# Rows of two layers turned by VectorE blocks and a trip through device memory instead of by TensorE

## What was changed

For tiles 0 to 22 of `LAYER3A` and `LAYER3B`, TensorE's `turn` is gone. VectorE transposes `ROW` in 32 x 32 blocks into `ZT`. The loading engine writes `ZT` (128 KB) to device memory, waits until it has landed, and issues four reads, which put the blocks in their places in `HT`. `HTHI` and `HTLO` are cut from `HT`. The product `dense_a` of such a tile comes at the end of the tile after next, one tile later than before. Step 24 catches up: it has the product of tile 22 after low half 0 and that of tile 23 at its end, and tiles 23 to 25 are transposed by TensorE as before. In layers A and B the write and reads of tile t-3 follow the load of tile t. The steps of A and B unroll their first four tiles instead of two.

```diff
+        def spare(home, pitch, i):
+            return -(-(home + 4 * pitch * (T - 3)) // 32) * 32 + 4 * F * i
+        ZT = {LAYER3A: [at(f"ZTA{s}", [P, F], F32, spare(h_at, HC, s)) for s in range(2)],
+              LAYER3B: [at(f"ZTB{s}", [P, F], F32, spare(base, FP, s)) for s in range(2)]}
+        HT = {LAYER3A: [at(f"HTA{s}", [P, F], F32, spare(h_at, HC, 2 + s)) for s in range(2)],
+              LAYER3B: [at(f"HTB{s}", [P, F], F32, spare(hn_at, FP, s)) for s in range(2)]}
...
+        MOVED = (LAYER3A, LAYER3B)
+        ALL_BUT_LAST = T - 4
+        BY_SP = (0, 1, 2, 3)
+        def moves(groups):
+            return 16 * len(groups)
+        def by_dma(p, t):
+            return p in MOVED and (not isinstance(t, int) or t <= ALL_BUT_LAST)
+        def lagging(p, k):
+            return p in MOVED and k.before(T - 2)
+        def catching_up(p, k):
+            return p in MOVED and isinstance(k.t, int) and k.t == T - 2
+        def statically(p):
+            return UNFOLDED if p == LAYER0 or p in MOVED else 2
+        def move(issue, eng, p, k, groups, arrived):
+            eng.wait_ge(rt_done, T * p + k.t + 1)
+            away = adjf[k.s, :, F:2 * F]
+            issue(away, ZT[p][k.s][:, :]).then_inc(zt_out[p][k.s], 16)
+            eng.wait_ge(zt_out[p][k.s], 16 * (k.u + 1))
+            wide = C * B
+            for g in groups:
+                source = away[g * B:(g + 1) * B, :].rearrange("i (q w) -> q i w", w=wide)
+                issue(HT[p][k.s][:, g * wide:(g + 1) * wide], source).then_inc(arrived[p][k.s], 16)
+        def turned_row(p, k):
+            return HT[p][k.s][:, :].rearrange("p (g a i) -> p a g i", a=C, i=B)
+        def split_row(row):
+            return row[:, :].rearrange("p (a g i) -> p a g i", a=C, i=B)
...
-            for p in (LAYER2, LAYER3A, LAYER3B):
-                load_all(p, adjb)
+            load_all(LAYER2, adjb)
+            for p in MOVED:
+                for t in range(3):
+                    load(p, Tile(t // 2, t % 2), adjb)
+                load(p, Tile(1, 1), adjb)
+                move(sp.dma_start, sp, p, Tile(0, 0), BY_SP, ht_by_sp)
+                with sp.Fori(2, T // 2) as u:
+                    for s in range(2):
+                        load(p, Tile(u, s), adjb)
+                        move(sp.dma_start, sp, p, Tile(u - 2 + s, 1 - s), BY_SP, ht_by_sp)
...
+                if by_dma(p, k.t):
+                    act.wait_ge(ht_by_sp[p][k.s], moves(BY_SP) * (k.u + 1))
+                    act.wait_ge(dense_done, n)
+                    nc.scalar.activation(split_row(HTHI), turned_row(p, k), ACT.Copy).then_inc(hthi_ready, 1)
+                    return
...
+                    if lagging(p, k) or catching_up(p, k):
+                        before = k.prev().prev()
+                        if beyond(k.t - 2):
+                            next_high(p, before.prev())
+                        if catching_up(p, k):
+                            turned(p, before)
+                        hi(p, k.next(), 0)
+                        if lagging(p, k) and beyond(k.t - 1):
+                            turned(p, before)
+                        row(p, k.prev())
+                        if catching_up(p, k):
+                            next_high(p, before)
+                            turned(p, k.prev())
+                        hi(p, k.next(), 1)
+                        return
...
+            def transposed(p, k):
+                dve.wait_ge(row_ready, T * p + k.t + 1)
+                if beyond(k.t - 1):
+                    dve.wait_ge(htlo_ready, T * p + k.t - 1)
+                    dve.wait_ge(ht_by_sp[p][k.s], moves(BY_SP) * k.u)
+                nc.vector.transpose(ZT[p][k.s][:, :].rearrange("p (g a i) -> p g a i", a=C, i=B),
+                                    ROW[:, :].rearrange("p (a g i) -> p g a i", a=C, i=B)).then_inc(rt_done, 1)
...
+                if by_dma(p, k.t):
+                    nc.vector.tensor_tensor(split_row(HTLO), turned_row(p, k), split_row(HTHI).bitcast(F32),
+                                            ALU.subtract).then_inc(htlo_ready, 1)
+                    return
...
+                    if lagging(p, k) or catching_up(p, k):
+                        before = k.prev().prev()
+                        if beyond(k.t - 2):
+                            next_low(p, before.prev())
+                        if catching_up(p, k):
+                            turned(p, before)
+                        lo(p, k, 1)
+                        if catching_up(p, k):
+                            dense(p, before)
+                        scaled(p, k.prev())
+                        if lagging(p, k):
+                            transposed(p, k.prev())
+                            if beyond(k.t - 1):
+                                turned(p, before)
+                        lo(p, k.next(), 0)
+                        if catching_up(p, k):
+                            next_low(p, before)
+                            turned(p, k.prev())
+                            dense(p, k.prev())
+                        elif beyond(k.t - 1):
+                            dense(p, before)
+                        return
...
+                    if catching_up(p, k):
+                        dense_a(p, k.prev().prev())
...
-                    if beyond(k.t) and not into_layer1 and p != LAYER1:
+                    if beyond(k.t) and not into_layer1 and p != LAYER1 and not lagging(p, k):
                         turn(p, k.prev())
...
+                    elif lagging(p, k):
+                        if beyond(k.t - 1):
+                            dense_a(p, k.prev().prev())
                     elif p != LAYER0 and beyond(k.t):
                         dense_a(p, k.prev())
-                tiles(pe, step, first=UNFOLDED if p == LAYER0 else 2)
+                tiles(pe, step, first=statically(p))
 # ---- launch: one core ----
```

More of the change, by code:

```diff
@@ L35 @@
 UNFOLDED = 4
+B = 32
 K = 32
@@ L284, in build @@
         node_ready = sem("node_ready")
+        zt_out = {p: [sem(f"zt_out_{p}_{s}") for s in range(2)] for p in (LAYER3A, LAYER3B)}
+        ht_by_sp = {p: [sem(f"ht_by_sp_{p}_{s}") for s in range(2)] for p in (LAYER3A, LAYER3B)}
         dense_done, dense_kept = sem("dense_done"), sem("dense_kept")
@@ L990, in step @@
                             dense_1(p, Tile(k.u - 1, 0))
-                tiles(act, step)
+                tiles(act, step, first=statically(p) if p else 2)
             dense_1(LAYER3C, LAST)
@@ L1532, in step @@
                         first_weights()
-                tiles(dve, step, first=UNFOLDED if p == LAYER0 else 2)
+                tiles(dve, step, first=statically(p))
             dve.wait_ge(xl_in[LAST.s], 16 * (LAST.u + 1))
```

## What the kernel has to compute

```python
dinv = jnp.sum(adj, axis=-1) ** (-0.5)
A = adj * dinv[:, None] * dinv[None, :]
h1 = x @ W1 + b1
n1 = _layernorm(jax.nn.relu(A @ h1) + h1, g1, be1)
h2 = n1 @ W2 + b2
n2 = _layernorm(jax.nn.relu(A @ h2) + n1, g2, be2)
h3 = n2 @ W3 + b3
n3 = _layernorm(jax.nn.relu(A @ h3) + n2, g3, be3)
```

## Baseline

| | |
|---|---|
| median of 3 runs | 2222.53 us (2221.03 to 2223.65) |
| profiled execution | 2221.84 us, span 2220.0 us, mean granted clock 0.997 |
| busy share of the span | PE 100%, VectorE 76%, ScalarE 41%, GpSimd 14% |
| chain that ended last | PE 94% of the span |
| loading queue | 282.12 MB in 38.7% of the time of 16 DMA engines |
| VectorE before the small product's result, 1400 to 1900 us | waits 57.0 us, in 41 tiles |

### Its profile

How to read it: one execution, slowest core, us unless ns; L and a number is a source line. 1 busy time by engine, 2 the same in 40 slices (tenths; PEclk the granted TensorE clock), 3 DMA queues, 4 the chain that set the end, 5 groups by cost and what they waited for, 6 DMA issues and landing times.

```text
span 2220.0 us, 41129 instructions
## 1 busy us (share of the span) xinstructions
PE 2210.2 (100%) x12922; PEld 1931.1 (87%) x12922; DVE 1697.9 (76%) x3442; ACT 911.2 (41%) x1171; POOL 300.9 (14%) x358
## 2 busy tenths in 40 slices
PE   9999999999999999999999999999999999999999
PEld 7999998888888888888888888888888888888888
DVE  7988888999886666666677767777777777777777
ACT  6444448999810000000013444444444444443332
POOL 5100002555500000000000000000000000002222
PEclk9999999999999999999999999999999999999999
DMA  4544443555310000000103455555555555556664
GB/s 150 172 154 154 154 154 124 173 173 176 126 42 10 20 10 19 10 19 10 71 9 103 168 189 173 179 186 165 173 168 182 170 169 171 167 182 220 219 214 139
DMA packets 66175, 292.31 MB, mean 132 GB/s; under 512 B 7344, under 2 KB 24112, under 8 KB 66096
## 3 DMA queue, kind: packets, MB, share of 16 engines
q1 hardware_dynamic: 55952, 282.12, 38.7%
q10 hardware_dynamic: 10144, 9.31, 1.3%
HBM read 284.59 MB, written 6.82 MB: 131 GB/s over the span
## 4 chain that ended last, share of the span: by engine, by line
PE 94%; DVE 1%; issue 1%; ACT 1%; POOL 0%; DVEq 0%; POOLq 0%; ACTq 0%
PE bank L1583 35%; PE bank L1548 30%; PE bank L1594 21%; PE bank L1579 3%; PE bank L1580 3%; PE bank L1635 1%; ACT H L743 0%; DVE LO L1045 0%; PE bank L1664 0%; POOL RSTD L611 0%; PE bank L1666 0%; PE bank L1861 0%; PE bank L1817 0%; ACT RAW L639 0%; PE bank L1610 0%
## 5 line engine op out<-in xcount | busy, mean ns | idle before, releaser
L1583 PE MATMUL bank<-H,HI 128*128 128x512 f32 x2002 | 499.0, 399 | 0.0
L1548 PE MATMUL bank<-EHI,H 128*128 128x512 f32 x1560 | 488.3, 394 | 0.0
L1388 DVE SCALAR_TENSOR_TENSOR ACC<-bank,NODE,ACC 128x256 f32<-128x256 f32 x806 | 352.7, 479 | 176.2 <-PE bank L1548 161.7
L1583 PEld LDWEIGHTS bank<-H,HI 128*128 128x128 f32 x2002 | 366.3, 189 | 75.9
L611 POOL TENSOR_TENSOR RSTD<-VE,HALF 128x1 f32 (+1 forms) x130 | 129.8, 999 | 1770.7 <-DVE VE L1108 1764.9
L1594 PE MATMUL bank<-H,LO 128*128 128x256 f32 (+1 forms) x2704 | 358.6, 283 | 0.0
L1548 PEld LDWEIGHTS bank<-EHI,H 128*128 128x128 f32 x1560 | 293.1, 188 | 68.5
L1594 PEld LDWEIGHTS bank<-H,LO 128*128 128x128 f32 x2704 | 341.6, 189 | 9.4 <-DVE LO L1045 0.3
L650 ACT ACTIVATE HI<-RAW 128x1664 fp32r<-128x1664 f32 x156 | 248.3, 1593 | 195.5 <-PE bank L1583 136.2
L1583 PE MATMUL bank<-LOW_HIGH,HI 128*128 128x512 f32 x1326 | 324.8, 394 | 0.0
L1548 PE MATMUL bank<-ELO,H 128*128 128x512 f32 x780 | 306.9, 393 | 0.0
(11 more groups left out here) (200 smaller groups left out, 2672.7 us busy)
## 6 DMA issues: line engine op xcount, KB each, us to landing
RAW<-in_adjb SPq DMA_DIRECT2D x156, 832.0 KB, 4.5
RAWX<-in_adjb SPq DMA_DIRECT2D x52, 832.0 KB, 4.5
RAWY<-in_adjb SPq DMA_DIRECT2D x52, 832.0 KB, 4.7
RAWZ<-in_adjb SPq DMA_DIRECT2D x52, 832.0 KB, 4.5
EW<-in_e_w SPq DMA_DIRECT2D x15, 512.0 KB, 3.5
adj_top<-X ACTq DMA_DIRECT2D x26, 128.0 KB, 4.7
XL<-adj_top SPq DMA_DIRECT2D x26, 128.0 KB, 4.2
out<-XL ACTq DMA_DIRECT2D x26, 128.0 KB, 2.4
```

The costliest lines, as they stand in the source:

```text
L1388: nc.vector.scalar_tensor_tensor(out=ACC[:, t, :], in0=source, scalar=column(NODE[:, t, :], 2 * i + k), in1=ACC[:, t, :], op0=ALU.mult, op ...
L1548: mm = nc.tensor.matmul(psum, lhs(l, a), rhs(r, a), start=a == 0 and i == 0, stop=a == C - 1 and i == 2)
L1583: mm = nc.tensor.matmul(pacc[s][:, :], lhs, both_parts(p, b), start=begin, stop=end and j == HB - 1)
```

## On the chip

New time over old: 1.0025, so close to no change.

The changed kernel took 2227.14 us (median of 10 runs, 2225.41 to 2231.26), the kernel before 2221.56 us beside it (2220.55 to 2226.77). The ratio is 1.0025, 95% interval 1.0015 to 1.0035: slower by 5.6 us. The profiled execution has a span of 2225.4 us against 2220.0 us.

What follows compares the result with a forecast made beforehand. The prediction took TensorE to bound the kernel where the change acts: 2222.5 - 9.2 for the transposes removed + 2 for waits at tile 22 = 2215 us, range 2211 to 2221, with 0.84 for faster by over 0.2%.

Steps and rivals of the forecast that it cites:

- What bounds the kernel: In the two changed stages, TensorE bounds: its groups follow without a gap, one tile every 10.03 us.
- The saving: TensorE in layers A and B: two transposes fewer in 46 tiles, 0.14 + 0.06 = 0.20 us each, 9.2 us.
- VectorE has room for its transpose: VectorE's added 128x256 transpose takes 0.4 to 0.5 us, against 1.4 us a tile waiting for the small product.
- The trip: Transposed rows through device memory, from ROW on: 8 to 9 us, within 13.1 us to the product one tile later.
- A write and reads, 2 to 2.5 each: Trip's term for the 128 KB write and the four reads: 2 to 2.5 us for each of the two.
- The end of a load ahead of the write, about 3: Trip's term for the end of a load ahead of it in the queue: about 3 us.
- The engine operations: Trip's term for three small engine operations, within its 8 to 9 us.
- Ordinary tiles fit: Away from each layer's end, the 8 to 9 us trip fits the 13.1 us from ROW to the product one tile later.
- The case that was feared: Loading engine held by write, and small reads, make rows or loads 1 us late every tile: 2260 us; slower by over 0.2%: 0.07.
- Tile 22 as the tight place: End of layers A and B: only 8.3 us from ROW, TensorE may wait 0.5 to 1.5 us, twice, about 2 us back.

## Review

### Why the prediction was wrong

The main cause: the trip of the transposed rows through device memory takes 11.3 us at tile 22 of layer A, from VectorE's transpose to ScalarE's cut, since its write lands in 6.2 us beside two loads issued just ahead of it and its four reads take another 4.6. The product that needs the rows comes sooner in step 24 than in other tiles, so TensorE waits 4.80 us in layer A and 3.51 us in layer B. With that tile alone cut from TensorE's transposes again, the kernel took 2216.3 us instead of 2227.1. With one plain read in place of the four, which leaves the rows unturned and so can't be used, it took 2209.8 us and TensorE never waited for the trip.

- **What bounds the kernel: right.** TensorE's groups follow one another without a gap, and what left its stream left the time, wherever nothing else came late.
- **The saving, forecast as 0.20 us in each of 46 tiles, 9.2 us: right in kind, too small.** A tile went from 10.03 to 9.79 us. Besides the 0.14 us of the transposes, the next low group fell from 1.61 to 1.54 us and the small product from 0.71 to 0.68 us. The kernel with one plain read was 0.52% faster than the one before, 11.6 us.
- **VectorE has room for its transpose: right.** The 128x256 transpose took 0.45 us, as estimated.
- **The trip, forecast as 8 to 9 us from ROW on: wrong, and this is the step that failed.** ROW to the end of HTLO took 12.9 us at tile 22 (1688.19 to 1701.06), in a room of 8.1 us (to 1696.32, when TensorE fell idle), where 8.3 had been read. Its terms were too small. "A write and reads, 2 to 2.5 each": from the first of four reads to the cut passed 4.63 us, of which 2.29 us are the four issues, the largest miss. "The end of a load ahead of the write, about 3", with 2 to 2.5 for the write itself: the write took 6.2 us in all, since both loads of the tile, not the end of one, run beside it. The engine operations with the gaps between them took 2.0 us, where about 1 was left for them. The page before has three 128 KB transfers of other stages. Only one, a write, landed in 2.4 us by the median, as the forecast had it; the other write took 4.7 (mostly 1.7 or 4.9 us in turn) and the read 4.2:

```profile
adj_top<-X ACTq DMA_DIRECT2D x26, 128.0 KB, 4.7
XL<-adj_top SPq DMA_DIRECT2D x26, 128.0 KB, 4.2
out<-XL ACTq DMA_DIRECT2D x26, 128.0 KB, 2.4
```

- **What was not thought of is that the trip moves the loads.** The loading engine stands still until the write has landed and then issues four reads, so both loads go out together after that, just ahead of the next write, which is slow for it, and so in nearly every tile. The first write of each layer, whose loads were still about 5 us apart, landed in 3.2 and 3.5 us in the same trace. The loads were only asked whether they come in time, and they do. With the whole trip issued by ScalarE, and the loads free again, the write landed in 3.3 us instead of 5.7 and the kernel took 2216.4 us; TensorE still waited 2.2 and 2.1 us at tile 22, as the reads now ran beside a load. With only the write moved to ScalarE the loads stayed together, it landed in 5.3 us and the kernel took 2226.6 us: the queue is worth 0.4 us of the 2.4.
- **Number and shape of the reads, not their packets.** One read with as many packets of 256 B took 2210.6 us, and one of 1 KB packets 2209.8. Four reads of plain rows, with the same packets, took 2218.8 us. (None of these three puts the blocks in their places.) So by the ratios (1.0025, 0.9977, 0.9945) the shape of the four reads is worth about 10.7 us and their number about 7.1 us; by the starts of TensorE's groups in the profiled executions it is 7.4 and 9.3 us. Each is worth some 7 to 11 us, and the two ways of reading it differ on which is the larger.
- **Ordinary tiles fit: nearly right.** 17 tiles have small delays of TensorE, 6.2 us in all, because the trip filled all the room. From ROW at 1608.93 to the next tile's product there were only 12.1 us and not the forecast 13.1, and HTLO was ready after 12.4. The case that was feared, everything 1 us late in every tile and 2260 us, didn't come, as no small delay was over 0.69 us; but what it named, the loading engine held by the write and the reads, is what was at work.
- **Tile 22 as the tight place, with 0.5 to 1.5 us of wait, twice: the right place, sized wrong.** The two waits, the restarts and the slower clock after them (granted 0.57 for 4 us in layer A) cost 10.5 us and not 2. Of these, 1.1 us lie in the stretches behind the waits. The sum with measured terms is 2221.6 - 11.6 + 10.5 + 6.2 = 2226.7 us, beside 2227.1 measured.

The Trainium skill, page "DMA: Bandwidth & Descriptors", section "Why a DMA increments its semaphore by 16 and not by 1", says that a DMA is spread over the largest number of engines up to 16 that divides the slowest dimension of both of its sides. The slowest dimension of the four reads' source is 4, which by that rule makes 4 engines, and it is 128 in all the reads that were faster. The runs agree in the direction, 4.63 us against 3.40 us from the first issue to the cut. The traces have two counts that bear on it: each of the four reads has 5 updates of its semaphore by DMA, each read of the three other forms 16; and of the 512 packets of 256 B at most 8 are under way at once in the changed kernel, and up to 19 with the four plain reads. Both fit fewer DMA engines for this shape. That this alone makes the transfer slow was not tried by itself.

The shape's cost divides between its longer issue (0.57 against 0.44 us each) and its slower transfer. By the median of layer A's trips the last packet ended 3.8 us after the first issue, against 2.8 with plain rows; the fourth issue began 1.76 us after the first, against 1.33. So about 0.4 of the 1.0 us is issue and about 0.6 transfer.

What stays open: whether another order of loads, write and reads on the loading engine would do as well, which was not tried, and why TensorE's clock fell after some waits and not after another.

### What to carry to other kernels

A trip through memory is priced from its issue to its use, with every issue and every landing on it, and its deadline is the earliest use, often at the end of a stage, where a lagging product catches up. Look first for transfers of that size in the trace at hand, and for their slowest ones: here 128 KB writes landed in 1.7 or in 4.9 us before anything was changed. When an engine that issues loads also has to wait for a landing, ask what that does to the times of the loads themselves: here transfers that had been spread over the tile became a burst ahead of the very write that the engine then waited for. Prefer one read to several, and give a trip with waits in it to an engine whose other work doesn't set the pace of the loads.

### What the runs showed of the hardware that was not expected

- Issuing a read is not free: 0.34 us for a plain 128 KB read, 0.39 us for one of 512 small packets, 1.76 us for four plain 32 KB reads and 2.29 us for four whose source has four column groups outermost.
- 512 packets of 256 B in one read landed in 2.3 us, 128 of 1 KB in 2.0 us.
- The same 128 KB write lands in 3.3 us when the two 832 KB loads ahead of it are issued some 4 us or more apart, and in 5.7 us when both are issued within about 3 us ahead of it; which engine issues it changes little (5.3 us).
- The four reads ended 3.8 us after the first issue with no load issued just ahead of them, and 4.9 us with one issued about 1 us ahead.
- Taking two 128-column transposes out of a full stream of products saves 0.24 us, not only the 0.14 us from their start to the next group's.
- After 4.8 us without products TensorE had a granted clock of 0.57 over the next 4 us, and of 1.00 after that. After the wait of 3.51 us in layer B the next stretch lost only 0.17 us. In the kernel whose trip ScalarE issues, waits of 2.2 and 2.1 us were followed by 0.60 and 0.57, and each next stretch lost 1.6 us: the price of a wait is not read from its length.
